# A two-layer decoder on eight cores: GpSimd's key squares, folded weights and turned keys in another order

## The diff under test

GpSimd waits for the rotated self-attention weights (a0_w) before it squares the keys. On TensorE, the last folded weight step (values0(7)) moves ahead of turn0(3), the turned keys of step 6 move from behind the first queries to behind the transposes of the normed activations, query_scales(0) moves from ahead of the queries of step 5 to between their halves, turned1(1) moves from behind the projections to behind weigh0(1), and the last keys of the second cross-attention (k1, 3) get PSUM bank 4. ScalarE and VectorE follow in the order of their copies and sums.

```diff
@@ -53,9 +53,9 @@
     both = (0, 1)
     early = [("k0", i) for i in range(8)] + [("va0", i) for i in range(8)] + [("kt0", 0), ("kt0", 1)]
     turned1, valued1 = (lambda g: [("vt1", g)]), (lambda g: [("v1", p, j) for p in (2 * g, 2 * g + 1) for j in both])
-    late = [("kt0", i) for i in range(2, 6)] + [("q0", 0), ("kt0", 6), ("q0", 1), ("kt0", 7)] + [("q0", i) for i in range(2, NP)]
+    late = [("kt0", i) for i in range(2, 7)] + [("q0", 0), ("kt0", 7)] + [("q0", i) for i in range(1, NP)]
     weighed = lambda u: [("w0", u, l) for l in both]
-    late += weighed(0) + turned1(0) + weighed(1) + weighed(2) + weighed(3) + turned1(1) + valued1(0) + turned1(2) + valued1(1)
+    late += weighed(0) + turned1(0) + weighed(1) + turned1(1) + weighed(2) + weighed(3) + valued1(0) + turned1(2) + valued1(1)
     rope = [(name, u) for u in range(NU) for name in ("qr", "qp", "qn")]
     behind = [("v1", 4, 0), ("va", 0), ("v1", 4, 1), ("v1", 5, 0), ("vt1", 3), ("v1", 5, 1)] + valued1(3)
     rest = [("k1", i) for i in range(4)] + [("q1", i) for i in range(NP)]
@@ -63,7 +63,8 @@
     fixed = dict(KEY_BANK)
     fixed.update((("w0", u, l), l) for u in range(NU) for l in both)
     fixed.update((("q0", i), i % 2) for i in range(NP))
-    fixed["vt1", 0] = 7
+    fixed["vt1", 0] = fixed["vt1", 1] = 7
+    fixed["k1", 3] = 4
     fixed.update(zip(rope, (0, 1, 7, 4, 5, 3, 0, 1, 7, 4, 5, 0)))
     fixed.update(zip(behind, (1, 0, 7, 1, 0, 7, 1, 0, 1, 7)))
     for n, name in enumerate(steps):
@@ -372,6 +373,7 @@
                                 k0T[:, b * T:(b + 1) * T].unsqueeze(1).broadcast_to([P, 8, T]),
                                 headmask.unsqueeze(2).broadcast_to([P, 8, T]), ALU.mult).then_inc(a0_kbd, 1)
 
+            g.wait_ge(a0_w, 1)
             for i in range(8):
                 t, q = i % 2, i // 2
                 raw = kraw[:, t, 4 * q:4 * q + 4, :].rearrange("p h n -> p (h n)")
@@ -499,10 +501,12 @@
                     last = mm(ps[:, b, l * CN:(l + 1) * CN], x1k_w[:, 2 * i + l, :], ctxT, start=True, stop=True, skip_group_check=True)
                 last.then_inc(step_mm, 1)
 
-            def queries(name, i, w):
+            def queries(name, i, w, between=None):
 
                 b = step(name, i)
                 for l in range(2):
+                    if l == 1 and between:
+                        between()
                     h = 2 * i + l
                     for k in range(KD):
                         last = mm(ps[:, b, l * CN:(l + 1) * CN], w[:, k, h * HD:(h + 1) * HD], XT[:, k, :], start=k == 0, stop=k == 1,
@@ -694,9 +698,9 @@
             values0(5)
             weigh0_self(2)
             values0(6)
+            values0(7)
             turn0(3)
             project0_self(2)
-            values0(7)
             weigh0_self(3)
             for i in range(2):
                 cross_keysT0(i)
@@ -705,6 +709,7 @@
                 cross_keysT0(i)
             wait_copied(pe, *max((n for n in STEPS[:STEPS.index(("q0", 0))] if step_bank(*n) == 7), key=STEPS.index))
             transposes(1)
+            cross_keysT0(6)
             pe.wait_ge(xt_ready, 1)
             pe.wait_ge(d_xq, 16)
 
@@ -717,9 +722,9 @@
                 score(U1, u, 4 + u % 2, T, lambda h, s: kT0[:, h, s * T:(s + 1) * T])
 
             for i in range(NP):
-                queries("q0", i, xq_w)
-                if i < 2:
-                    cross_keysT0(6 + i)
+                queries("q0", i, xq_w, (lambda: query_scales(0)) if i == 5 else None)
+                if i == 0:
+                    cross_keysT0(7)
                 if i == 1:
                     pe.wait_ge(const_g, 3)
                 if i >= 2 and i % 2 == 0:
@@ -728,7 +733,6 @@
                     score1(0)
                 if i == 4:
                     score1(1)
-                    query_scales(0)
                 if i == 6:
                     score1(2)
             turn_pairs(U1, 0)
@@ -740,6 +744,7 @@
             pe.wait_ge(r_rq, 2)
             turned1(0)
             weigh0(1)
+            turned1(1)
             turn_pairs(U1, 2)
             project0(0)
             weigh0(2)
@@ -748,9 +753,9 @@
             weigh0(3)
             project0(2)
             project0(3)
-            turned1(1)
             values1_pair(0)
             values_out("v1", 1, 0, x1o_w, 0, True)
+            wait_copied(pe, "vt1", 1)
             transposes(2)
             values_out("v1", 1, 1, x1o_w, 0, True)
 
@@ -958,6 +963,8 @@
 
             transposes(4)
             def score4(u):
+                if u == 0:
+                    wait_copied(pe, "k1", 3)
                 for i in (2 * u, 2 * u + 1):
                     wait_copied(pe, "q1", i)
                 if u >= 2:
@@ -1079,6 +1086,9 @@
             turned0(1)
             exp0(2)
             values0_copy(3)
+            values0_copy(4)
+            turned0(2)
+            exp0(3)
             act.wait_ge(k_red, 8)
             act_(kss[:], kss[:], ACT.Ln, scale=1.0 / HD, bias=eps5).then_inc(k_ln, 1)
             act.wait_ge(k_ln, 1)
@@ -1086,13 +1096,10 @@
             act.wait_ge(d_const, N_CONST)
             act_(gqk_c, gq_c, ACT.Copy, scale=gk_c).then_inc(gains, 1)
             act_(qkw_c, qw_c, ACT.Copy, scale=kw_c).then_inc(gains, 1)
-            values0_copy(4)
-            turned0(2)
-            exp0(3)
             values0_copy(5)
             values0_copy(6)
+            values0_copy(7)
             turned0(3)
-            values0_copy(7)
 
             def turned_keys(i):
                 n, b, _ = STEP_AT["kt0", i]
@@ -1461,12 +1468,16 @@
                     v.wait_ge(U0.o_done, u - 1)
                 v.tensor_copy(OT0[:, u % 2, :], bank(2, P)).then_inc(U0.ot_v, 1)
 
-            for u in range(2):
-                key_sums(2 * u + 4)
-                key_sums(2 * u + 5)
-                divide0(u + 1)
-                weighed0(u)
-                front0(u + 2)
+            key_sums(4)
+            key_sums(5)
+            divide0(1)
+            weighed0(0)
+            front0(2)
+            key_sums(6)
+            divide0(2)
+            weighed0(1)
+            front0(3)
+            key_sums(7)
             divide0(3)
             weighed0(2)
             weighed0(3)
@@ -1481,6 +1492,7 @@
             v.wait_ge(d_x, 16)
             layer_norm(0, beside=lambda: turned_keys(3))
             turned_keys(5)
+            turned_keys(6)
 
 
             def softmax_max(U, u, beside=None):
@@ -1534,8 +1546,8 @@
             for i in range(NP - 1):
                 b = step_wait(("q0", i))
                 v.tensor_copy(qT[:, 2 * i:2 * i + 2, :].rearrange("p h n -> p (h n)"), bank(b)).then_inc(step_free[b], 1)
-                if i < 2:
-                    turned_keys(6 + i)
+                if i == 0:
+                    turned_keys(7)
                 if i == 0:
                     masks()
                 if i == 1:
```

## The program it belongs to

```python
x = _layernorm(x + _L0_attn_ref(x, ...))             # 16 heads of 16, rope over the head index, causal
x = _layernorm(x + _L0_xattn_ref(x, ctx, ...))       # q = rmsnorm(x Wq) gq, k = rmsnorm(ctx Wk) gk, 16 heads of 128
x = _layernorm(x + _L0_ffn_ref(x, ...))              # int8 weights
x = _layernorm(x + _L1_attn_ref(x, ...))
x = _layernorm(x + _L1_xattn_ref(x, ctx, mask, ...))
x = _layernorm(x + _L1_ffn_ref(x, ...))
```

## Baseline

| | |
|---|---|
| time, median of 3 | 245.15 us |
| profiled execution | 244.75 us |
| its span, slowest core (core 0) | 243.0 us |
| spans of the eight cores | 240.3 to 243.0 us |
| mean granted TensorE clock of a core | 0.983 to 0.996 |
| PE busy | 217.4 us, 89% |
| PEld busy | 163.5 us, 67% |
| DVE busy | 134.2 us, 55% |
| ACT busy | 115.5 us, 48% |
| POOL busy | 53.4 us, 22% |

### One profiled run, no edit

How to read it: one execution, slowest core, us unless ns; L and a number is a source line. 1 busy time by engine, 2 the same in 40 slices (tenths; PEclk the granted TensorE clock), 3 DMA queues, 4 the chain that set the end, 5 groups by cost and what they waited for, 6 DMA issues and landing times.

```text
span 243.0 us, 4343 instructions; the slowest of 8 cores (240.3 to 243.0 us)
## 1 busy us (share of the span) xinstructions
PE 217.4 (89%) x1767; PEld 163.5 (67%) x1767; DVE 134.2 (55%) x296; ACT 115.5 (48%) x220; POOL 53.4 (22%) x58
## 2 busy tenths in 40 slices
PE   2989997699898999999997889999998899988990
PEld 1543656577676887697574556878886788754990
DVE  1398983575778002456499687394325228625345
ACT  2022666222457211756549596626673363543452
POOL 1776299300000000000000000033430060392001
PEclk9999999889999999999999999999999999999998
DMA  6999954999529800000000000820000000000001
GB/s 176 273 338 321 319 233 113 305 324 289 185 80 326 289 3 0 0 3 1 0 3 2 3 0 0 259 104 0 0 0 3 0 0 3 4 0 0 3 0 43
DMA packets 3620, 24.32 MB, mean 100 GB/s; under 512 B 560, under 2 KB 1040, under 8 KB 2320
## 3 DMA queue, kind: packets, MB, share of 16 engines
q1 hardware_dynamic: 3600, 24.04, 31.0%
HBM read 23.77 MB, written 0.26 MB: 99 GB/s over the span
## 4 chain that ended last, share of the span: by engine, by line
PE 56%; ACT 13%; DVE 11%; DMA 8%; POOL 5%; SPq 3%; issue 2%; DVEq 0%; ACTq 0%
DMA HL<-in_f 8%; PE ps L774 7%; PE ps L508 7%; PE ps L594 6%; PE ps L903 4%; PE ps L556 4%; PE ps L980 4%; PE ps L470 4%; SPq L303 3%; PE ps L788 3%; POOL S_r L384 3%; POOL S L389 3%; PE ps L945 2%; PE ps L914 2%; ACT S L1212 2%
## 5 line engine op out<-in xcount | busy, mean ns | idle before, releaser
L395 POOL TENSOR_TENSOR S_r<-S,S_r 128x1024 fp32r<-128x1024 f32 x4 | 9.6, 2393 | 127.9 <-ACT S_r L1290 127.9
L1014 ACT ACTIVATE S<-ps 128x512 f32<-128x512 f32 x36 | 21.1, 594 | 29.8 <-PE ps L444 13.0
L774 PE MATMUL ps<-HL_r,S_r 128*128 128x256 f32 x136 | 18.3, 283 | 1.1 <-ACT HL_r L1177 1.0
L774 PEld LDWEIGHTS ps<-HL_r,S_r 128*128 128x128 f32 x136 | 16.9, 188 | 2.1 <-issue 1.6
L508 PE MATMUL ps<-first,S 128*128 128x256 f32 x64 | 16.8, 412 | 0.7 <-ACT first L1018 0.7
L1344 DVE TENSOR_TENSOR Y<-ps,X 128x512 f32<-128x512 f32 x4 | 2.8, 692 | 24.0 <-PE ps L594 16.0
L470 PE MATMUL ps<-S,VT 128*64 128x256 f32 x128 | 15.8, 387 | 0.0
L556 PEld LDWEIGHTS ps<-S 128*64 128x64 f32 x384 | 12.2, 137 | 3.9 <-issue 3.9
L903 PE MATMUL ps<-OT,S 128*128 128x256 f32 x64 | 14.5, 379 | 0.0
L508 PEld LDWEIGHTS ps<-first,S 128*128 128x128 f32 x64 | 12.4, 202 | 3.1 <-ACT first L1018 0.9
L594 PE MATMUL ps<-S,OT 128*128 128x256 f32 x64 | 14.4, 381 | 0.0
(11 more groups left out here) (226 smaller groups left out, 464.0 us busy)
## 6 DMA issues: line engine op xcount, KB each, us to landing
S<-in_x_q SPq DMA_DIRECT2D x2, 2048.0 KB, 18.1
S<-in_x SPq DMA_DIRECT2D x1, 3072.0 KB, 13.6
S<-in_l_o SPq DMA_DIRECT2D x1, 3072.0 KB, 25.3
S<-in_x_o SPq DMA_DIRECT2D x2, 1024.0 KB, 15.9
S<-in_l_comp SPq DMA_DIRECT2D x1, 2048.0 KB, 13.5
S<-in_f SPq DMA_DIRECT2D x1, 2048.0 KB, 9.3
S<-in_x_k SPq DMA_DIRECT2D x2, 512.0 KB, 8.9
S<-in_x_v SPq DMA_DIRECT2D x1, 1024.0 KB, 12.2
```

Of the source, the lines that this page charges most:

```text
L395: g.tensor_tensor(x1q_lo[:, :, cut], x1q_w[:, :, cut], x1q_hi[:, :, cut].bitcast(F32), ALU.subtract).then_inc(q1_wlo, 1)
L774: last = mm(ps[:, 2 + 2 * s + j % 2, 0:CN], w[s][:, k, j * P:(j + 1) * P], x[:, k, :], start=n == 0 and k == 0, stop=n == len(gu) - 1 and ...
L1014: act_(dst, bank(b), ACT.Copy).then_inc(step_free[b], 1)
```

## Timing with the edit

Faster: a run takes 1.2% less time than it did.

The kernel with the change took 242.22 us (median of 6, 241.50 to 242.99), the kernel before 245.15 us (median of 5): ratio 0.9881, 95% interval 0.9854 to 0.9908, so 2.9 us less. One more execution of the kernel before (270.07 us), and some in the experiments, ran in a second, slower state with a lower granted clock; all times, ratios and differences in this text are of the fast executions alone.

A forecast was written before the change was run, and what follows sets the result against it. TensorE is busy 89% of the span, so moves pay only where it idles and the work fits. 0.2 + 0.6 + 0.8 + 0.6 + 0.4 + 0.3 = 2.9 us, less 0.3: 245.15 - 2.6 = 242.5 us, between 240.4 and 244.4.

The forecast's parts named there:

- GpSimd, and not the self-attention, sets the first norm: Around the first norm: GpSimd's conversions (6.70 us) and key scalings (6.45 us) set the wait; self-attention 1.3 us earlier hardly moves it.
- 0.2 us from less contention between VectorE and GpSimd: Ahead of the first norm: later squares free VectorE's weight rotation; less contention between the two engines gains 0.2 us.
- 0.6 us for the turned keys of step 6: Behind the first norm: turned keys run while ScalarE copies the transposed activations; the queries behind them come about 0.6 us earlier.
- Half a chance that the clock stays up, 0.8 us: First queries: 3.38 us before, about 1.7 at full clock; less idle time ahead may keep it up; half a chance, 0.8 us.
- 0.6, 0.4 and 0.3 us for the query scales, turned1(1) and the last second-layer keys: Later waits: query_scales(0) stops waiting 0.61 us, turned1(1) nets 0.4, last keys lose a 0.70 us wait, transposes 0.3 earlier.
- 0.3 us taken off for copies that come earlier in the queues: ScalarE's and VectorE's queues: 0.3 us deducted from the summed gain for copies that now come earlier.
- The way to a slower kernel, key scalings late because the key sums moved: First norm: moved key sums and later squares push key scalings past 35.93 us; norm slips 2 us, clock falls; 246.2 us.

## Afterwards

### Why the prediction was right, and what in it was wrong

The forecast was 242.5 us, the time 242.22, 2.9 us under the kernel before, inside the range of 240.4 to 244.4. The main cause is that four blocks of TensorE work moved into waits of TensorE on the chain, or out of its way. On cores at full clock they shorten it by 1.9 us: 0.43 (turned keys of step 6; first query to weigh0(0), where the cross-attention's weighted sums begin, from 24.99 to 24.55 us), 0.64 (query scales; with the turned keys 23.91), 0.41 (turned1(1), weigh0(0) to the feed-forward from 27.51 to 27.11 us) and 0.42 (last keys of the second layer, from there to their queries 7.72 to 7.30 us). With these four and nothing else the kernel took 0.9912 of the time before, beside 0.9890 for the whole change on the same chip.

That the sum came out so near is partly luck. On the two slowest cores 0.7 us of it did not come about (0.2 for contention, 0.17 of the turned keys, 0.33 of the clock); the 0.3 us that had been taken off for the copies did not come about either, and the later moves gave 0.17 us more.

**GpSimd, and not the self-attention, sets the first norm: right.** With only the part ahead of the first norm (GpSimd's squares later, the folded weights and key sums in the new order) the norm's addition came up to 1.3 us earlier after the first conversion (11.34 against 12.64 us), the first query 16.99 us after it as before, and the time was 1.0010 of before. One thing was missing: in the profile of the kernel before this held on four of eight cores. Where the weights landed early, at 27.6 to 28.1 us, the self-attention was last and the first query came 17.9 to 18.1 us after the conversion. The slowest core was not one of these.

**0.2 us from less contention between VectorE and GpSimd: wrong.** The contention is there. The rotation of the self-attention weights on VectorE, with GpSimd's squares where they run beside it, before (core 0) and after (core 6):

```profile
11.70 2.14 DVE L1446 TENSOR_TENSOR S<-S 128x512 f32<-128x512 f32 x2
13.87 1.41 DVE L1447 TENSOR_TENSOR S<-S 128x512 f32<-128x512 f32 x1
11.82 2.91 POOL L379 TENSOR_TENSOR S<-S 128x512 f32<-128x512 f32 x2 [0.51 <-DVE S L1398]
```

```profile
12.87 1.41 DVE L1453 TENSOR_TENSOR S<-S 128x512 f32<-128x512 f32 x2
14.31 0.69 DVE L1454 TENSOR_TENSOR S<-S 128x512 f32<-128x512 f32 x1
15.08 2.04 POOL L381 TENSOR_TENSOR S<-S 128x512 f32<-128x512 f32 x2 [4.29 <-DVE S L1454]
```

Three products of 1.07, 1.07 and 1.41 us beside GpSimd's squares became 0.70, 0.70 and 0.69 us without them. The Trainium skill, "SBUF — State Buffer", section "Who interferes with whom", says that a VectorE instruction with two SBUF inputs and a GpSimd instruction that reads SBUF shut each other out; these rows agree. But on the two slowest cores GpSimd needs 6.66 us before and 6.65 after from its first conversion of the feed-forward weights to its first scaling of the keys, so nothing of it reached the chain.

**0.6 us for the turned keys of step 6: right in kind, 0.43 measured.** The wait for ScalarE's copy that they moved into had been 0.69 us; the block fills 0.44 us of it at full clock, and 0.25 us is left.

**Half a chance that the clock stays up, 0.8 us: it did not stay up, and 0.5 us came another way.** The step behind the 0.8 was that the change leaves less idle time ahead of the first queries. It doesn't. TensorE's waits around the norm, before (core 0) and after (core 6):

```profile
42.52 1.06 PE L452 MATMUL ps<-early,S 128*128 128x128 f32 x8 [0.32 <-POOL S L389]
44.88 0.67 PE L433 MATMUL ps<-early,X 128*128 128x128 f32 x4 [1.30 <-DVE X L1360]
46.24 1.25 PE L508 MATMUL ps<-first,S 128*128 128x256 f32 x3 [0.69 <-ACT first L1018]
```

```profile
42.52 1.06 PE L454 MATMUL ps<-early,S 128*128 128x128 f32 x8 [0.85 <-POOL S L391]
44.88 0.94 PE L435 MATMUL ps<-early,X 128*128 128x128 f32 x4 [1.30 <-DVE X L1367]
```

The turned keys cut the wait ahead of the queries from 0.69 to 0.25 us (at full clock), and the earlier self-attention lengthened the one for GpSimd's scalings from 0.32 to 0.85 us: 2.31 us of waiting before, 2.40 after. The clock fell on five of eight cores in both profiles. With the turned keys moved alone it fell on three, with the part ahead of the norm alone on eight. With the whole change and five unused matmuls ahead of the norm's transposes, in the waits of 0.85 and 1.30 us, it stayed at 2.4 GHz on all eight cores of the profile. So the idea that more work there keeps the clock up is borne out, and this change does not supply that work.

The gain came another way. Before, the clock fell to 1.2 GHz at 45 to 47 us, with a full load of queries behind it, and cost 1.4 to 1.7 us. After, it fell at 43.5 to 45 us on four cores, when part of the slow time is spent waiting for the norm, and cost 1.0 to 1.2 us; on the fifth it fell at 40 us and cost 0.2 us. On the two slowest cores that is 1.68 against 1.21 us. That the fall comes earlier was not forecast, so the size of this term is luck. The Trainium skill, "TensorE: Matmul & The Clock Gate", section "What's actually happening", says that half rate is the default and activity releases it. The rows agree on the half rate: the granted clock went to 0.50 in each fall and then back to 1.00. The same section of the Trainium skill says that the point of the release varies from run to run of one kernel. That fits cores which run one program and lose the clock at different times, or not at all; no run here shows what picks them.

**0.6, 0.4 and 0.3 us for the query scales, turned1(1) and the last second-layer keys: right,** with 0.64, 0.41 and 0.42 measured. With the keys' wait of 0.70 us gone, the transposes of the fourth norm start 0.53 us earlier against the first of those keys (5.81 us behind them, 6.34 before). They now wait 0.28 us for the norm, and 0.42 us of the gain reaches the queries.

**0.3 us taken off for copies that come earlier in the queues: wrong.** Nothing of it appears; the stretches add up without it. Sum measured on the two slowest cores: 1.9 us of fills and 0.5 of the clock, against 2.6 predicted and 2.9 timed.

**The way to a slower kernel, key scalings late because the key sums moved: it happens, but off the slowest core.** After, core 5:

```profile
28.36 6.69 POOL L386 CAST S_r<-HL 128x768 fp32r<-128x768 int8 x8 [3.27 <-DMA HL<-in_f]
35.64 8.47 POOL L391 TENSOR_TENSOR S<-S,krs 128x512 f32<-128x512 f32 x8 [0.58 <-ACT krs L1095]
```

GpSimd waits 0.58 us for the keys' reciprocal norms, and the first query comes 17.62 us after the conversion instead of 17.0. In a second profile of the changed kernel it comes 17.69 to 19.24 us after the conversion on three cores; on the last of them GpSimd reached the scalings 2.23 us late, and its granted clock had been 0.81 from 19 to 33 us. Two cores with 0.82 there had no such wait, so the clock alone doesn't make it. The moves ahead of the norm bring cores whose self-attention was last from 17.9 to 17.0 us; these late scalings, and the clock, are where they give it back.

### What to carry to other kernels

Look for the waits of the engine that fills the chain and put its own work there: each of four moves paid 0.4 to 0.6 us, where the idle brackets in front of the next instruction showed 0.6 to 0.95. The bracket is about the limit; what a block pays is bounded by its own length and by the new wait that it meets. Speeding up a branch that joins a slower one pays nothing on the cores where it is not the last, and can cost: it lengthens the idle time before the join. Cut all cores at the same instructions: differences of 0.4 us then show to 0.02 us, which no time of the slowest core can show.

### What the runs showed of the hardware that was not expected

- A faster branch made the clock worse. Between 38 and 52 us it fell on 18 of 24 cores in the three profiles in which the moves ahead of the norm were made and no unused matmuls added, and on 13 of 32 in the four without these moves. With these moves alone three cores spent nearly 7 us at half clock instead of 3.4, and a mean granted clock under 0.980 stood on 22 of 72 cores, against 3 of 144 before.
- Five unused matmuls of 128 x 256 around the norm kept it at full rate on the eight cores of the profile. The time was 0.4 us less than with the change alone, which is within the noise of the two.
- The end of a core is its first conversion plus 208.1 us at full clock after the change (cores 0 and 3: 28.33 and 27.55 us, last instructions of the engines at 236.4 and 235.7 us). The first conversion lies between 27.6 and 30.9 us over cores and profiles, so the landing of one load moves the time by more than any single part of this change.
